# Differential attention with a quantised FFN on eight cores: float32 score drain with row maximum, GpSimd map scaling, projections matrix by matrix

**Profiler page.** How to read it: one execution, slowest core, us unless ns; L and a number is a source line. 1 busy time by engine, 2 the same in 40 slices (tenths; PEclk the granted TensorE clock), 3 DMA queues, 4 the chain that set the end, 5 groups by cost and what they waited for, 6 DMA issues and landing times.

```text
span 2585.3 us, 32551 instructions; the slowest of 8 cores (2473.3 to 2585.3 us)
## 1 busy us (share of the span) xinstructions
PE 2309.1 (89%) x10240; PEld 1014.7 (39%) x10240; DVE 1447.4 (56%) x2225; ACT 1243.2 (48%) x2274; POOL 63.1 (2%) x122
## 2 busy tenths in 40 slices
PE   5999979798989997979998988898987649999995
PEld 2444434343434443434443433343433214444442
DVE  0255646454646654646555554555655626777776
ACT  0155646465646665646655555555655811111111
POOL 0000000000000000000000000000000010000000
PEclk9889989899989999989998999898999979999998
DMA  9537494949494867686596859685777583444432
GB/s 159 86 68 122 83 108 80 102 78 118 78 112 85 129 86 111 89 99 108 92 95 90 99 95 90 93 101 89 118 137 145 104 267 82 132 107 104 116 96 66
DMA packets 687766, 272.67 MB, mean 105 GB/s; under 512 B 668400, under 2 KB 668400, under 8 KB 682736
## 3 DMA queue, kind: packets, MB, share of 16 engines
q1 hardware_dynamic: 670608, 201.38, 47.2%
q0 software_dynamic: 16992, 69.21, 17.6%
HBM read 148.91 MB, written 25.17 MB: 67 GB/s over the span
## 4 chain that ended last, share of the span: by engine, by line
PE 60%; DVE 12%; SPq 12%; DMA 9%; issue 3%; ACT 3%; DVEq 0%; POOL 0%; ACTq 0%; POOLq 0%
PE psP L187 35%; PE psS L206 13%; SPq L150 12%; PE psO L218 8%; DMA vv<-vt 3%; DMA dt<-p 3%; PE psS L399 2%; DVE p L291 2%; DMA xw<-xT 2%; ACT dump L441 2%; DMA oc<-osc 1%; PE psP L419 1%; DVE tf L530 1%; DVE xr L535 1%; DVE f L533 1%
## 5 line engine op out<-in xcount | busy, mean ns | idle before, releaser
L260 ACT ACTIVATE p<-psS 128x1024 bf16<-128x1024 f32 x1024 | 1047.6, 1026 | 800.5 <-PE psS L206 658.3
L187 PE MATMUL psP<-xw,wr 128*128 128x512 bf16 x5120 | 1315.1, 391 | 55.3 <-DVE vt L274 27.9
L187 PEld LDWEIGHTS psP<-xw,wr 128*128 128x128 bf16 x5120 | 511.6, 100 | 704.3 <-issue 175.8
L206 PE MATMUL psS<-qk 128*128 128x512 bf16 x2048 | 628.5, 389 | 137.4 <-ACT p L260 137.1
L291 DVE SCALAR_TENSOR_TENSOR p<-p,gg 128x2048 bf16<-128x2048 bf16 x256 | 602.0, 2352 | 27.0 <-DVE p L289 0.5
L206 PEld LDWEIGHTS psS<-qk 128*128 128x128 bf16 x2048 | 199.6, 99 | 404.6 <-issue 196.5
L218 PE MATMUL psO<-dt,vv 128*128 128x512 bf16 x1024 | 271.8, 390 | 36.0 <-DMA dt<-p 35.8
L274 DVE CAST qk<-psP 128x512 bf16<-128x512 f32 x256 | 175.7, 686 | 213.4 <-PE psP L187 213.1
L399 PE MATMUL psS<-xw,oc 128*128 128x512 bf16 x1024 | 228.5, 385 | 20.8 <-DMA oc<-osc 20.8
L282 DVE TENSOR_TENSOR ss<-acc 128x2 f32<-128x2 f32 x256 | 40.3, 157 | 364.3 <-ACT p L260 364.3
L441 ACT ACTIVATE dump<-xr 128x1024 bf16<-128x1024 f32 x64 | 67.6, 1057 | 351.4 <-DVE xr L535 261.8
(11 more groups left out here) (39 smaller groups left out, 467.4 us busy)
## 6 DMA issues: line engine op xcount, KB each, us to landing
wr<-wqkv POOLq DMA_DIRECT2D x80, 512.0 KB, 11.8
xr<-x SPq DMA_DIRECT2D x16, 1024.0 KB, 5.5
out<-xr SPq DMA_DIRECT2D x16, 1024.0 KB, 5.2
xw<-xT POOLq DMA_DIRECT2D x4, 2048.0 KB, 48.7
osc<-ot SPq DMA_DIRECT2D x64, 128.0 KB, 2.7
xw<-wo POOLq DMA_DIRECT2D x16, 512.0 KB, 9.5
oc<-osc SPq DMA_DIRECT2D x16, 512.0 KB, 7.0
wf<-wffn POOLq DMA_DIRECT2D x16, 512.0 KB, 15.0
```

The source lines that it names most:

```text
L187: mm = te.matmul(psP[:, (g % 2) * 512:(g % 2) * 512 + 512], wr[:, (i % WSLOTS) * 2048 + c * 128:(i % WSLOTS) * 2048 + (c + 1) * 128], xw[: ...
L206: mm = te.matmul(psS[k % 2][:, n * 512:(n + 1) * 512], q, qk[h % 2][:, k0:k0 + 512], start=True, stop=True)
L260: sc.activation(out, psS[k % 2][:], AF.Exp, scale=INV_SQRT_HD, accum_out=acc[:, (s % 4) * 4 + j:(s % 4) * 4 + j + 1]).then_inc(sEXP, 1)
```

**Old kernel.**

| what | value |
|---|---|
| time, median of 3 runs | 2589.63 us (2583.49 to 2719.22) |
| profiled execution, slowest core (3) | 2585.3 us span |
| spans of the 8 cores | 2473.3 to 2585.3 us |
| TensorE busy | 2309.1 us (89%) |
| VectorE busy | 1447.4 us (56%) |
| ScalarE busy | 1243.2 us (48%) |
| GpSimd busy | 63.1 us (2%) |
| exponential of 128x1024 out of PSUM (L260) | 1024 times, mean 1026 ns, and 197 ns for each accumulator read |
| projection evacuation 128x512 on VectorE (L274) | mean 686 to 692 ns |
| PV evacuation 128x512 on ScalarE (L246) | 0.58 us |
| granted TensorE clock, mean of core 3 | 0.941 |

**Computes.**

```python
x = x[8, 2048, 2048]                      # one batch item for each core
q1, k1, q2, k2, v = (heads(x @ w.T) for w in (q1_w, k1_w, q2_w, k2_w, v_w))   # 16 heads of 128
attn1 = softmax(q1 @ k1.T / sqrt(128));  attn2 = softmax(q2 @ k2.T / sqrt(128))
out = (attn1 - lam * attn2) @ v           # lam: one value for each head
x = layernorm(x + out @ o_w.T)
x = layernorm(x + ffn(x))                 # ffn: per-token int8 quantisation, one 2048x2048 matmul, float16 out
```

**Change tried.** Scores are no longer read by ScalarE from PSUM. VectorE drains each 128x1024 tile to SBUF as float32, multiplied by the negative scale, with the running minimum as its accumulator (that is the row maximum, negated); three PSUM buffers hold scores instead of two. ScalarE then takes one exponential of 128x2048 for each map, with the maximum as its bias, and evacuates the projections as well. GpSimd multiplies both maps by their factors (1/sum, and -lambda/sum), and VectorE adds them. The projections of a later head run matrix by matrix, V first, and the V transpose is issued in step 3. Projections and PV share one PSUM tensor, in one order of groups. Weights of a later head have three slots in SBUF instead of seven.

```diff
+        psS = [... nc.psum_tensor(f"psS{i}", [128, 1024], F32) for i in range(3)]
+        psG = E(nc.psum_tensor("psG", [128, 1024], F32))
+        order = [("p", 0, g) for g in range(GPH)]
+        for w in range(NB * H):
+            h, q = w // 4 + 1, w % 4
+            fives = [("p", h, g) for g in range(5 * q, 5 * q + 5)] if h < H else []
+            order += fives[:1] + ([("v", w - 2, 0)] if w >= 2 else []) + fives[1:]
+        def tile_of(h, grp):
+            return (grp // NM, grp % NM) if h == 0 else (grp % NB, grp // NB)

 GpSimd, for each step
+                    g.wait_ge(sRC, s + 1)
+                    g.tensor_scalar(p1map, p1map, rr[...], 1.0, OP.mult, OP.mult).then_inc(sSC, 1)
+                    g.tensor_scalar(p2map, p2map, rr[...], neglam[:, h:h + 1],
+                                    OP.mult, OP.mult).then_inc(sSC, 1)

 SyncE
-                    if s % NT == NT - 2 and s // NT + 1 < H:
+                    if s % NT == 3 and s // NT + 1 < H:
                         vtrans(s // NT + 1)

 ScalarE
-                        sc.activation(out, psS[k % 2][:], AF.Exp, scale=INV_SQRT_HD, accum_out=acc[...])
+                    sc.wait_ge(sDR, 2 * i + 2)
+                    sc.activation(out, sc_[:, (i % 3) * S:(i % 3 + 1) * S], AF.Exp,
+                                  bias=mx[:, col:col + 1], scale=-1.0, accum_out=zs[...]).then_inc(sEXP, 1)
+        # and the evacuation of every group of psG, before each exponential, as far as it is due

 VectorE
-                def evac(g): ...
-                def combine(s): ...     # sum, reciprocal, gain, tensor_scalar, scalar_tensor_tensor
+                def drain(k):
+                    ve.wait_ge(sS, k + 1)
+                    if half == 0 and i >= 3:
+                        ve.wait_ge(sEXP, i - 2)
+                    if half == 1:
+                        ve.wait_ge(sDR, k)
+                    ve.tensor_scalar(out, psS[k % 3][:], -INV_SQRT_HD,
+                                     mx[:, col - 1:col] if half else None, OP.mult, OP.min,
+                                     accum_out=mx[:, col:col + 1]).then_inc(sDR, 1)
+                def invert(s): ...      # reciprocal of the two sums
+                def join(s):
+                    ve.wait_ge(sSC, 2 * s + 2)
+                    ve.tensor_tensor(p, p, e2[...], OP.add).then_inc(sD, 1)
                 for s in range(NSTEP):
+                    drain(4 * s)
+                    drain(4 * s + 1)
+                    if s >= 1:
+                        invert(s - 1)
+                    drain(4 * s + 2)
+                    if s >= 2:
+                        join(s - 2)
+                    drain(4 * s + 3)
```

More of the change, by code:

```diff
@@ L25 @@
 NSTEP = H * NT
-WSLOTS = 7
-PVLAG = 6
+WSLOTS = 3
+NGRP = H * GPH + NB * H
 INV_SQRT_HD = 1.0 / np.sqrt(128.0)
@@ L58, in build_program @@
         sX = [sXA, sXB, sXC, sXD]
+        sW0 = sems(*[f"sW0{i}" for i in range(NM)])
         sW = sems(*[f"sW{i}" for i in range(WSLOTS)])
-        sPJ, sEV, sS, sEXP, sST, sD, sPV, sOE, sVT = sems(
-            "sPJ", "sEV", "sS", "sEXP", "sST", "sD", "sPV", "sOE", "sVT")
+        sG, sGE, sS, sDR, sEXP, sRC, sSC, sD, sVT = sems(
+            "sG", "sGE", "sS", "sDR", "sEXP", "sRC", "sSC", "sD", "sVT")
         sDT = sems("sDT0", "sDT1", "sDT2", "sDT3")
         sOW = sems("sOW0", "sOW1")
+        sNL = E(nc.semaphore("sNL"))
         sWO = sems("sWO0", "sWO1", "sWO2", "sWO3")
@@ L76, in build_program, with pos_of, unit_limit @@
         neglam = E(nc.sbuf_tensor("neglam", [128, H], F32))
[L77 to L80, removed]
+        mx = E(nc.sbuf_tensor("mx", [128, 16], F32))
+        zs = E(nc.sbuf_tensor("zs", [128, 8], F32))
+        rr = E(nc.sbuf_tensor("rr", [128, 8], F32))
         scale_all = E(nc.sbuf_tensor("scale_all", [128, NT], F32))
         xw = E(nc.sbuf_tensor("xw", [128, NC_ * S], BF16))
-        psS = [E(nc.psum_tensor("psS0", [128, 1024], F32)), E(nc.psum_tensor("psS1", [128, 1024], F32))]
-        psP = E(nc.psum_tensor("psP", [128, 1024], F32))
-        psO = E(nc.psum_tensor("psO", [128, 1024], F32))
+        psS = [E(nc.psum_tensor(f"psS{i}", [128, 1024], F32)) for i in range(3)]
+        psG = E(nc.psum_tensor("psG", [128, 1024], F32))
[4 more added lines that the diff above has]
+            order += fives[:1] + ([("v", w - 2, 0)] if w >= 2 else []) + fives[1:]
+        order += [("v", NB * H - 2, 0), ("v", NB * H - 1, 0)]
+        pos = {key: n for n, key in enumerate(order)}
+        assert len(order) == NGRP
+        def tile_of(h, grp):
+            return (grp // NM, grp % NM) if h == 0 else (grp % NB, grp // NB)
+        def pos_of(h, tb, m):
+            return pos[("p", h, tb * NM + m if h == 0 else m * NB + tb)]
+        win = [GPH * NC_]
+        for w in range(NB * H):
+            win.append(win[-1] + NC_ * ((5 if w < NB * (H - 1) else 0) + (1 if w >= 2 else 0)))
+        def unit_limit(k):
+            w, r = k // 16, k % 16 + 1
+            n = (win[w + 1] - win[w]) // NC_
+            return win[w] + (min(NC_, 4 * r) if n == 1 else n * r)
         blk = E(nc.Block())
@@ L95, in build_program @@
             vv = [A(nc.sbuf_tensor("vv0", [128, NT, 128], BF16))]
-            p1 = A(nc.sbuf_tensor("p1", [128, 4 * S], BF16))
-            p2 = A(nc.sbuf_tensor("p2", [128, 3 * S], BF16))
+            with nc.sbuf_tensor("w0", [128, NM * 2048], BF16) as w0:
+                pass
+            sc_ = A(nc.sbuf_tensor("sc", [128, 3 * S], F32))
+            e1 = A(nc.sbuf_tensor("e1", [128, 4 * S], BF16))
+            e2 = A(nc.sbuf_tensor("e2", [128, 3 * S], BF16))
             dt = [A(nc.sbuf_tensor("dt0", [128, NT, 512], BF16)), A(nc.sbuf_tensor("dt1", [128, NT, 512], BF16))]
@@ L101, in build_program, with w0load @@
             ot = A(nc.sbuf_tensor("ot", [128, 1024], BF16))
[L103 to L106, removed]
             @blk.gpsimd
             def _(g):
+                def w0load(i):
+                    g.dma_start(out=w0[:, i * 2048:(i + 1) * 2048], in_=w_d[i]).then_inc(sW0[i], 16)
                 def wload(i):
+                    if i >= NM + WSLOTS:
+                        h, m = (i - WSLOTS) // NM, (i - WSLOTS) % NM
+                        g.wait_ge(sG, pos_of(h, NB - 1, m) + 1)
+                        g.wait_ge(sW[i % WSLOTS], 16 * ((i - NM) // WSLOTS))
                     g.dma_start(out=wr[:, (i % WSLOTS) * 2048:(i % WSLOTS + 1) * 2048],
@@ L115, in xload, with scale_maps @@
                     g.dma_start(out=xw[:, tb * 8192:(tb + 1) * 8192], in_=xt_d[tb]).then_inc(sX[tb], 16)
-                wload(0)
+                def scale_maps(s):
+                    h = s // NT
+                    g.wait_ge(sRC, s + 1)
+                    p = e1[:, (s % 4) * S:(s % 4 + 1) * S]
+                    g.tensor_scalar(p, p, rr[:, (s % 4) * 2:(s % 4) * 2 + 1], 1.0,
+                                    OP.mult, OP.mult).then_inc(sSC, 1)
+                    p = e2[:, (s % 3) * S:(s % 3 + 1) * S]
+                    g.tensor_scalar(p, p, rr[:, (s % 4) * 2 + 1:(s % 4) * 2 + 2], neglam[:, h:h + 1],
+                                    OP.mult, OP.mult).then_inc(sSC, 1)
+                w0load(0)
                 xload(0)
                 for i in range(1, NM):
-                    wload(i)
+                    w0load(i)
                 for tb in range(1, NB):
                     xload(tb)
[L123 to L128, removed]
-                    wload(i)
+                for i in range(NM, NM + WSLOTS):
+                    wload(i)
+                g.wait_ge(sNL, 1)
+                nxt = NM + WSLOTS
+                for s in range(NSTEP):
+                    scale_maps(s)
+                    while nxt < H * NM and 16 * (nxt - WSLOTS - NM + 1) <= 5 * s:
+                        wload(nxt)
+                        nxt += 1
             @blk.sync
@@ L166, in _, with proj @@
                     dtrans(s)
-                    if s % NT == NT - 2 and s // NT + 1 < H:
+                    if s % NT == 3 and s // NT + 1 < H:
                         vtrans(s // NT + 1)
[L169 to L172, removed]
+                    if s % 4 == 3 and s >= 7:
+                        owrite((s - 7) // 4)
+                owrite(NB * H - 1)
             @blk.tensor
             def _(te):
[L176 to L179, removed]
+                def proj(h, grp, c):
+                    tb, m = tile_of(h, grp)
+                    n = pos[("p", h, grp)]
+                    i = NM * h + m
                     if c == 0:
[L181 to L186, removed]
+                        if h == 0:
+                            if tb == 0:
+                                te.wait_ge(sW0[m], 16)
+                            if m == 0:
+                                te.wait_ge(sX[tb], 16)
+                        elif tb == 0:
+                            te.wait_ge(sW[i % WSLOTS], 16 * ((i - NM) // WSLOTS + 1))
+                        if n >= 2:
+                            te.wait_ge(sGE, n - 1)
```

(121 more changed lines are left out.)

37 lines of the change are left out of this document (15 added, 22 removed).

**After the run.** Run time went down by 3.4%.

The changed kernel takes 2480.79 us (median of 4 runs, 2479.16 to 2481.09) against 2586.56 us before: a ratio of 0.966, 95% interval 0.961 to 0.971. Some executions fall in a slower state with a lower granted clock on one die or both; they stand in no ratio and in no time of an experiment here, so a ratio is not the quotient of the medians beside it. The kernel is faster. A run's time is some 1.5 us above its longest span (2479.16 against 2477.6 us in the profiled run).

The account below looks back on a forecast made before the run. VectorE was to bound attention: 7.1 us a step at best, 7.8 us with GpSimd's interference. 256 steps made 1997 us against 1956, a loss of 41 us, plus some 10 us at the end: 2640 us, range 2450 to 2890.

Parts of the forecast that it names:

- slower as the likeliest side: Whole kernel: slower by over 2% at chance 0.50, against 0.18 for within 2% and 0.32 for faster by over 2%.
- VectorE's work in a step: Attention step: drains, join, reciprocal and waits need 7.1 us at best, 8.2 us with a slow join; 7.8 us taken.
- TensorE's 6.9 us a step: Attention phase before the change: TensorE bounds it, and its matmuls cost 6.9 us a step.
- 0.9 us of loss a step above it: First fifteen heads before the change: steps take some 0.9 us more than the matmuls need, lost mostly near head boundaries.
- The early V transpose removes most of that loss: Head boundaries: transposing V early removes most of the some 0.9 us a step lost above the matmuls.
- four drains: VectorE's step: four 128x1024 float32 reads from PSUM, each 1.22 us plus 0.08 us for the accumulator, 5.2 us.
- reciprocal and waits on own results: VectorE's step: 0.17 us for the reciprocal and about 0.5 us for waits on its own results.
- join by itself: VectorE's adding of two maps: estimated 1.2 us a step if bf16 doubles its rate, otherwise 2.35 us.
- lost to GpSimd: VectorE's step: 0.5 us or more lost if join and GpSimd hold each other up; 0.7 in the table.
- The other side: Faster case: double-rate join, no harm between join and GpSimd, 7.2 us a step, near 2480 us; faster by over 2%: 0.32.
- Contention between VectorE and GpSimd: Attention step: join and GpSimd's scaling read SBUF at once; if one holds up the other, VectorE loses 0.5 us or more.
- Some 10 us for the longer drain of the pipeline at the end.: End of the attention phase: the longer pipeline drain adds some 10 us to the kernel.

**Why the prediction was wrong.**

The prediction was 2640 us, with slower as the likeliest side; the kernel came out at 2481 us, 3.4% faster. The step that failed is VectorE's work in a step of attention (128 queries of one head, 256 steps in all): it was summed to 7.1 us without GpSimd's interference and measured about 6.1.

**The main cause of the gain.** It is the matrix-by-matrix order of the projections, because it spreads the weight loads. In row-block order all five weight matrices of a head come free in the last row block, so five loads were issued within 22 us at each head boundary; the transposes of the attention maps, on the same DMA engines, then took up to 34 us instead of 4.4, ScalarE waited for them (141 us in fifteen waits on the slowest core) and everything behind it stood. With the order and the early V transpose alone, and the rest of the kernel as before, the time was 2394.3 us, a ratio of 0.922. With the old order and the later weight loads left out it was 2392.9 us. With the new order and the V transpose left late it was 2413.4 us. What the change does besides (float32 drain, GpSimd's scaling, the exponentials and evacuations moved with them) takes 87 us of this back; on its own, in the old order, it was not run.

**TensorE's 6.9 us a step, and 0.9 us of loss a step above it.** Right. With the join moved to where it does not meet GpSimd, so that VectorE had room, the changed kernel ran its steps at 6.9 us, TensorE's own pace. The order and the early V transpose alone shortened the stretch from the first transpose of a map to the last from 1955.3 to 1759.6 us, by 196 us of the 216 that 0.9 us in each of 240 steps come to.

**"The early V transpose removes most of that loss."** Right that the loss at the boundaries would go, wrong in what removes it. The early V transpose accounts for 20 us of some 190; the loads carried the rest. With the loads left out and the V transpose as late as before, VectorE's waits for it fell from 222.2 to 3.6 us. The row on which the prediction's step rested named a transpose as what ScalarE waited for. The question not asked was why a transpose that mostly lands in 4 us took 20, and what else was on the DMA engines then.

**VectorE's work in a step: the step that failed.** The prediction put VectorE at 7.1 us at best and took 7.8 us with GpSimd's interference. Measured: 7.06 us with the interference in it. By terms:

| term, us a step | predicted | measured |
|---|---|---|
| four drains | 5.2 | 4.9 (1.20, 1.35, 1.21 and 1.13 from start to next start, one wait of 0.13 for a drain's own result in it) |
| reciprocal and waits on own results | 0.7 | 0.1 (the next drain starts 0.08 after the reciprocal) |
| join by itself | 1.2 | 1.1 (start to next start where GpSimd is idle) |
| lost to GpSimd | 0.7 | 0.9 (2151 ns against 1220) |

The interference was there, and somewhat larger than forecast. What was mis-sized is VectorE's own work: 7.1 us against about 6.1. The sum took each duration as a slot of its own (1.22 and 0.08 us a drain) and added 0.5 us of waits on top. In the timeline the accumulator read and the next start lie within the tail of the drain, and all but one of these waits are over when they are reached. That microsecond a step decides the sign. With the interference at its measured 0.9 us the prediction's sum would have been 8.0 us, slower still; with its own work at 6.1 us and its 0.7 us of interference it would have been 6.8 us, under TensorE's 6.9. At 7.8 us a step the 256 steps take 1997 us, at 7.06 us 190 us less; an end that was 43 us longer than forecast gave part of that back.

**The other side, "near 2480 us".** The measured time lies there by luck. That path took 7.2 us a step with a join that runs at double rate and does not meet GpSimd. The join does run at double rate, but it meets GpSimd in nearly every step and loses 0.9 us. The time came out near because errors cancel: VectorE's own work was 1 us a step smaller than summed, which outweighs the 0.9 us lost, so that at 7.06 us the steps took some 36 us less than at 7.2 (256 x 0.14), and the end of the attention phase took 53 us more.

**Contention between VectorE and GpSimd.** Right in kind, with 0.9 us a step where 0.7 was taken. With the join moved ahead of the reciprocal, to where GpSimd is idle, it took 1220 ns instead of 2151, GpSimd's second scaling 2044 instead of 3001, and the kernel 2430.7 us instead of 2480.8. The Trainium skill, page "SBUF — State Buffer", section "Who interferes with whom", says that a VectorE instruction with two SBUF inputs contends with a GpSimd instruction that reads SBUF, and that the port pair which the two engines share is an exclusive lock. This trace agrees: the join that started at 1001.09 us ended 1.08 us behind the scaling that was already running, and the next scaling was longer by about the same. The Trainium skill, page "VectorE: DVE Perf Modes", section "The perf-mode tier table (the rule you actually need)", gives 1224 ns for a bf16 `tensor_tensor` of 2048 elements; the 1220 ns of the moved join agree, so the join does run at the double rate that the prediction could only assume.

**"Some 10 us for the longer drain of the pipeline at the end."** Wrong in size, and the reason was not seen: it was 52.7 us. The loads of the output projection's weights used to be spread over the last projected head, four at a time. In the new order the input is in use to the last group, and GpSimd, which issues them, first has its last scalings to do. So all 16 came at once, beside the last transpose, which landed after 51.9 us; from the end of the last join to TensorE's next matmul no engine computed for 52 us. The loads' own packets filled 88.3% of the DMA engines' time from 1915 to 1970 us. Without those loads the kernel took 2435.3 us, 45 us less. Issuing them two a step in steps 240 to 247 made it 2493.8 us, 13 us more: two stalls of 36 us took the place of one of 61.

**What the rest of the change costs.** The order alone gives 2394.3 us and the whole change 2480.8. Of the 87 us, the run with the join moved recovers 50, and the one without the loads 45; they weren't tried together, and the kernel with only the order and the early V transpose has stalls of its own by the same 16 loads, which it issues within 20 us (35.5 us of ScalarE's waits), so the two parts need not add up. What the float32 drain brings apart from time, a maximum taken off before the exponential, has no bearing on this sum.

**What to carry to other kernels.**

When an engine waits for a transfer that is usually short, ask what else the DMA engines carry at that moment and which release sent it there: the order of the matmuls decides when weight slots come free, and so whether loads come evenly or in a burst. When an engine in order is near the bound, take its cost per operation from start to start on the timeline, not from durations plus waits: here that was 1 us a step, and the sign of the result. Look at more than the slowest core: here core 0 of the kernel before, at 2473.3 us, was as fast as the changed kernel's cores (2467.9 to 2477.6), and the gain lay in how far the others stalled. Before work is moved to GpSimd, place VectorE's two-input instructions where GpSimd is idle; here that was a join moved by one drain, and 50 us.

**What the runs showed of the hardware.**

- A DMA transpose of 128x2048 bf16 that mostly lands in 4.3 us took up to 34.3 us beside five loads of 512 KB issued within 22 us, and 51.9 us beside 16 of them issued within 9 us.
- Byte for byte, a transpose holds the DMA engines no longer than a load when they don't meet. With no load near (kernel before, 1159 to 1194 us) the packets of the transposes' queue took 42.0% of the 16 engines' time for 2.75 MB, 5.3 us a MB; loads spread over the heads (kernel after, 500 to 1500 us) took 16.0% for 23.07 MB, 6.9 us a MB. Beside the five loads (kernel before, 1070 to 1130 us) it was 76.0% for 3.69 MB, 12.4 us a MB, for the transposes' queue, and 33.1% for 2.62 MB, 7.6 us a MB, for the loads: the transposes' packets are the ones that slow down.
- The loads came from GpSimd's queue and the transposes from SyncE's, and yet each burst of loads held the transposes up. The Trainium skill, page "DMA: Bandwidth & Descriptors", section "Issuing engines are not separate DMA queues", says that DMAs of all issuing engines run on the same 16 DMA engines and interleave; the trace agrees, with 34.3 us beside the five loads.
- Two loads a step for four steps were enough to hold the transposes up so long that GpSimd stood for 36 us, while five loads spread over a head of 16 steps left no wait of ScalarE for a transpose.
- GpSimd scales a 128x2048 bf16 map in 1.96 to 2.04 us when the join does not meet it, VectorE in 0.74 us (190.5 us for 256 in the kernel before).
- A drain of 128x1024 float32 from PSUM with a running minimum takes VectorE 1.21 us with a constant second operand, and 1.28 us when it is read from SBUF.
